# Two transformer layers on one core: the gates of the modulation formed in four column groups

## The edit

The gates are formed like the other parts, in four groups of 32 partitions; ScalarE copies all 128 partitions, and a further product with the selector of ones (`sum_row`) adds the four groups into 4 rows of the same bank. VectorE reads the row from PSUM instead of SBUF. The first gate of layer 0 is made one step later (after `mod_columns(0, 3)`), the second at u = 3 instead of u = 1. Waits keep the banks, and the buffer `h32[:, 1]`, which holds the signs and later the sums, until the gates are made.

```diff
         def mod_used(at):
             l, q = at // MOD_CH, at % MOD_CH
-            return (gate_row_done, 2 * l + (1 if q == 2 else 2)) if q in (2, 5) else \
+            return (gate_summed, 2 * l + (1 if q == 2 else 2)) if q in (2, 5) else \
                 (mod_turned, cols_count(l, q) + 1)
...
-                rows = TILE if is_gate(at) else P
-                a_.activation(mod_row_of(at)[0:rows], ps[0:rows, MOD_BANK[at], :], ACT.Copy).then_inc(row_ev, 1)
+                a_.activation(mod_row_of(at), ps[:, MOD_BANK[at], :], ACT.Copy).then_inc(row_ev, 1)
...
             def take_sums(group):
                 b, q = group // 4, group % 4
+                if group == 0:
+                    act.wait_ge(gate_row_done, 2)
...
             def make_gate(l, w):
                 at = MOD_CH * l + (2, 5)[w]
-                dve.wait_ge(row_ev, at + 1)
+                dve.wait_ge(gate_summed, 2 * l + w + 1)
...
-                row = mod_row_of(at)[0:B]
+                row = ps[0:B, MOD_BANK[at], :]
...
-            make_gate(0, 0)
             dve.wait_ge(wqkv_lo_done, 2)
             mod_columns(0, 3)
+            make_gate(0, 0)
...
                     mod_columns(0, 4)
+                if u == 3:
                     make_gate(0, 1)
...
                 for k in range(KC):
                     c, w = silu_c[:, k, :], wmod_of(at)[:, k, :]
-                    if is_gate(at):
-                        ins = t_.matmul(ps[0:TILE, MOD_BANK[at], :], c, w, start=k == 0, stop=k == KC - 1)
-                    else:
-                        ins = t_.matmul(ps[k * TILE:(k + 1) * TILE, MOD_BANK[at], :], c, w, start=True, stop=True)
+                    ins = t_.matmul(ps[k * TILE:(k + 1) * TILE, MOD_BANK[at], :], c, w, start=True, stop=True)
...
+            def sum_row(at):
+                pe.wait_ge(row_ev, at + 1)
+                t_.matmul(ps[0:B, MOD_BANK[at], :], tile_sum[:], mod_row_of(at), start=True,
+                          stop=True).then_inc(gate_summed, 1)
...
             def turn_sums(group):
                 pe.wait_ge(sums_ev, group + 1)
+                if group == 0:
+                    pe.wait_ge(gate_row_done, 2)
...
             turn_row(3)
+            sum_row(2)
...
             for u in range(B * UNITS):
+                if u == 1:
+                    pe.wait_ge(gate_row_done, 1)
                 score(u)
...
                 if u == 2:
+                    sum_row(5)
                     pe.wait_ge(mod_cols, 4)
-                    pe.wait_ge(row_ev, 6)
...
             turn_row(MOD_CH + 3)
+            sum_row(MOD_CH + 2)
...
             fold(4)
             fold(5)
+            sum_row(MOD_CH + 5)
...
             query(0)
+            pe.wait_ge(gate_row_done, 4)
             for n in range(2 * H1):
```

More of the change, by code:

```diff
@@ L352, in build @@
         mod_cols = sem("mod_cols")
+        gate_summed = sem("gate_summed")
         gate_row_done = sem("gate_row_done")
```

## What the kernel has to compute

```python
x = L0_attn_x                                    # [4, 256, 512]
mod = (_silu(L0_c) @ L0_wmod).reshape(4, 6, 1, -1)       # [4,512] @ [512,3072]
sa, ca, ga, sb, cb, gb = (mod[:, i] for i in range(6))
ga = (2 * (ga >= 0) - 1) * jnp.maximum(jnp.abs(ga), 0.25)
gb = (2 * (gb >= 0) - 1) * jnp.maximum(jnp.abs(gb), 0.25)
h = _layernorm(x) * (1 + ca) + sa
x = x + ga * attention(h)                        # 32 heads of 16, 8 kv heads, causal
h = _layernorm(x) * (1 + cb) + sb
x = x + gb * experts(h)                          # top 2 of 16, and a shared one
# layer 1: its own mod, linear attention over a memory, then a dense ffn of 1376
```

## The kernel as it stood

| | |
|---|---|
| time, median of 3 | 828.03 us |
| profiled execution, its time / its span | 827.67 us / 825.9 us |
| PE busy | 746.9 us (90%) |
| DVE / ACT / POOL busy | 420.9 / 391.4 / 378.8 us |
| chain that ended last, by engine | PE 41%, DVE 6%, POOL 4%, ACT 1% |
| granted TensorE clock, mean | 0.971 |

### Its profile

One profiled execution on the slowest core, in us unless ns is written; L12 is line 12 of the kernel. 1 busy time (PEld: TensorE's weight loads), 2 busy tenths in 40 slices (PEclk: granted clock), 3 DMA queues, 4 the chain that ended last, 5 costly groups with the idle time before them and its releaser, 6 DMA issues.

```text
span 825.9 us, 12463 instructions
## 1 busy us (share of the span) xinstructions
PE 746.9 (90%) x4378; PEld 575.4 (70%) x4378; DVE 420.9 (51%) x796; ACT 391.4 (47%) x997; POOL 378.8 (46%) x293
## 2 busy tenths in 40 slices
PE   4687999999879999899999994899999999999996
PEld 2445777868657778776666632778888778887885
DVE  2517677676775847622111129796986642122013
ACT  2356797897891445123444433345445333242421
POOL 2424141513230465432222147867677567665652
PEclk9978999999999999899999997799999999999999
DMA  8334130020401334259956764542223212324221
GB/s 353 133 105 131 48 113 18 23 106 2 155 1 61 119 115 191 85 192 346 384 179 210 244 243 147 160 144 77 77 89 115 77 69 85 115 77 166 76 90 52
DMA packets 35244, 106.81 MB, mean 129 GB/s; under 512 B 5024, under 2 KB 6048, under 8 KB 31472
## 3 DMA queue, kind: packets, MB, share of 16 engines
q1 hardware_dynamic: 24656, 81.37, 27.7%
q0 software_dynamic: 3760, 12.32, 5.1%
q10 hardware_dynamic: 6768, 12.32, 4.0%
HBM read 89.45 MB, written 16.55 MB: 128 GB/s over the span
## 4 chain that ended last, share of the span: by engine, by line
PE 41%; DVE 6%; POOL 4%; issue 2%; ACT 1%; DMA 0%; POOLq 0%; DVEq 0%; ACTq 0%
PE ps L1706 10%; PE ps L1708 9%; PE ps L1707 9%; PE ps L2106 7%; PE ps L2120 3%; PE ps L2094 1%; POOL pair_row L807 1%; PE ps L2199 1%; DVE wmod L1640 1%; POOL w_lo L702 1%; DVE x L1645 1%; DVE xn L1370 1%; POOL act_lo L737 1%; DVE x L1377 1%; PE ps L1962 1%
## 5 line engine op out<-in xcount | busy, mean ns | idle before, releaser
L1706 PE MATMUL ps<-act_hi,w_hi 128*128 128x512 f32 x304 | 121.8, 401 | 7.5 <-POOL act_lo L737 3.6
L1708 PE MATMUL ps<-act_hi,w_lo 128*128 128x512 f32 x304 | 119.5, 393 | 0.0
L1707 PE MATMUL ps<-act_lo,w_hi 128*128 128x512 f32 x304 | 119.5, 393 | 0.0
L975 ACT ACTIVATE probs<-ps,less_max 128x128 f32<-128x128 f32 (+1 forms) x256 | 105.2, 451 | 19.9 <-DVE less_max L1307 19.3
L702 POOL TENSOR_TENSOR w_lo<-w_in,w_hi 128x1024 fp32r<-128x1024 f32 (+1 forms) x46 | 98.0, 2130 | 27.6 <-ACT w_hi L857 27.5
L743 POOL TENSOR_TENSOR inner_lo<-inner,inner_hi 128x512 fp32r<-128x512 f32 x46 | 61.0, 1325 | 102.8 <-ACT inner_hi L1075 102.7
L1307 DVE TENSOR_REDUCE less_max<-ps 128x2 f32<-128x512 f32 (+1 forms) x96 | 61.9, 686 | 61.4 <-PE ps L1828 61.4
L1075 ACT ACTIVATE inner_hi<-inner 128x512 fp32r<-128x512 f32 x46 | 28.9, 628 | 132.2 <-PE ps L1708 80.5
L1706 PE MATMUL ps<-w_hi,inner_hi 128*128 128x512 f32 x184 | 75.1, 408 | 5.1 <-POOL inner_lo L743 2.5
L1423 DVE SCALAR_TENSOR_TENSOR inner<-ps,scales,silu 128x512 f32<-128x512 f32 x22 | 16.5, 750 | 117.1 <-PE ps L1708 95.5
L1708 PE MATMUL ps<-w_hi,inner_lo 128*128 128x512 f32 x184 | 73.0, 397 | 0.0
(11 more groups left out here) (222 smaller groups left out, 1470.5 us busy)
## 6 DMA issues: line engine op xcount, KB each, us to landing
w_expert<-in_experts SPq DMA_DIRECT2D x16, 768.0 KB, 7.4
w_in<-in_dense SPq DMA_DIRECT2D x22, 512.0 KB, 3.6
wmod<-in_wmod SPq DMA_DIRECT2D x8, 1024.0 KB, 9.2
wmod<-in_heads_wo SPq DMA_DIRECT2D x8, 1024.0 KB, 4.8
slot_rows<-xn ACTq DMA_DIRECT2D x31, 256.0 KB, 4.0
w_in<-in_dense SPq DMA_DIRECT2D x22, 256.0 KB, 2.6
w_in<-in_shared SPq DMA_DIRECT2D x8, 512.0 KB, 5.0
gates<-gates_d SPq DMA_DIRECT2D x4, 1024.0 KB, 4.9
```

Source lines behind the costliest of these rows:

```text
L975: ins = a_.activation(probs[:, slot, cols], ps[:, slot, cols], ACT.Exp, bias=less_max[:, slot, p:p + 1], accum_out=prob_sums[:, sum_of(u % ...
L1706: t_.matmul(out, w[0], xs[0], start=first, stop=False)
L1707: t_.matmul(out, w[0], xs[1], start=False, stop=False)
L1708: return t_.matmul(out, w[1], xs[0], start=False, stop=last)
```

## Measured

Faster: a run takes 0.9% less time than it did.

The kernel with the change takes 822.26 us (median of 6 runs, 819.88 to 823.58); beside it on the same chip the kernel before takes 829.64 us (median of 6, 826.99 to 831.82). The ratio is 0.991, with a 95% interval of 0.9881 to 0.9939: 5.1 to 9.9 us saved. The profiled execution took 822.87 us, with a span of 821.1 us.

A forecast was written before the change was run, and what follows sets the result against it. The prediction took TensorE in layer 0 to be the bound, except for its idle wait at the second gate. Its terms, 2.6 + 3.0 - 1.8 + 3.3 = 7.1 us, taken as 7, gave 821.0 us, range 815.5 to 825.5.

The forecast's parts named there:

- The place of the second gate: Layer 0, second gate made at u = 3: TensorE's idle time before the next scores falls from 5.3 to 2 us, 3.3 gained.
- The row from PSUM keeps the gate's steps free of GpSimd: Second gate on VectorE: with its row from PSUM, fewer steps held up by GpSimd's SBUF work; no size of its own.
- The second gate's product: Layer 0, on TensorE's path: the product falls from 4.89 us to about 1.94, 3.0 us off; its further product costs 0.9.
- The first gate: Layer 0, on TensorE's path: the product falls from 3.62 us to about 1.06, 2.6 us off; its further product costs 0.9.
- Layer 1: Before layer 1's first query TensorE waits 3.59 us for GpSimd's act_lo, so shorter gates only lengthen a wait: 0 gained.
- Nearly all kept.: Whole kernel: of the summed 7.1 us nearly all stays to the end, as TensorE is the bound behind it; 7 taken.

## Afterwards

### Why the prediction was right, and where its steps were not

It forecast 821.0 us from 828.03, 7 us sooner; measured are 822.26 us beside 829.64 us for the kernel before, 7.4 us sooner (ratio 0.991, interval 0.9881 to 0.9939, or 5.1 to 9.9 us). The main cause is the new place of the second gate of layer 0: with the kernel before changed in this alone, the gate made at u = 3 instead of u = 1, the time was 825.09 us beside 829.49, ratio 0.9943 (0.992 to 0.9965). The rest comes from the column groups. All four gates in columns with the second one left at u = 1 gave 824.80 us, ratio 0.995 (0.9926 to 0.9975); but no part of them gave it alone: the first gate 1.0000, the second at u = 1 1.0012, layer 1's two 1.0006. In the traces it is the second gate's shorter product that gains time; what it is worth in the whole time is not shown.

That the number came out so near is partly luck. One term of 1.7 us was worth nothing, a gain of the clock was left out, and the two profiled executions are only 4.8 us apart: 3.9 us gained from the first to the second scores and 3.2 us from there to the sixth, 0.9 us lost ahead of them and 1.4 us behind them.

- **The place of the second gate** (forecast: 5.3 us of idle time become 2, 3.3 us gained). Right in the place and in the total, not in how it is made up. TensorE's wait of 5.33 us became waits of 1.35, 0.97 and 1.16 us at three places, 3.5 us and not 2; with the gate put back to u = 1 the wait was 6.34 us. Moving the gate alone took 3.8 us off the way from the second to the sixth scores (20.51 to 16.75 us), of which only 1.6 us are idle time. The other 2.1 us are busy time, which the prediction had at nothing: the granted clock there was 1.00 instead of 0.83, as it did not fall behind the long wait. Nor is the long wait the gate's four steps alone: with only the first gate in columns the steps of the second took 3.4 us instead of 5.3, and TensorE still waited 5.21 us, as a small step of VectorE just ahead of them (128x8) had taken 2.33 us instead of 0.17 beside GpSimd.
- **The row from PSUM keeps the gate's steps free of GpSimd.** True of the steps that read it, but of little worth. At u = 1 the steps that read PSUM took 0.67 us each beside GpSimd, but the two with operands in SBUF alone took 2.32 and 1.63 us: 5.4 us for the gate, as before (5.3). At u = 3 GpSimd's act_lo had ended, at 72.08 us, when the first step with operands in SBUF alone began, at 72.24, and the gate took 2.5 us; with the row in SBUF at the same place it took 3.2 us. So the source is worth 0.6 us at the new place and nothing at the old one. The Trainium skill, page "SBUF — State Buffer", section "Who interferes with whom", says that a VectorE instruction with two inputs in SBUF, or in one of its two-port modes, shares a port with GpSimd, and one with a single SBUF input outside these modes doesn't. The trace agrees: the step with one input in PSUM and one in SBUF ran in 0.67 us beside GpSimd's head sums, and the next two waited.
- **The second gate's product** (forecast: 4.89 us become 1.94, 3.0 us off). Right in size. The stretch from the first to the second scores took 9.40 to 9.57 us in the three traces with no gate of layer 0 in columns and 6.44 and 6.85 us in the two with the second in columns but not the first: 2.6 to 3.1 us off. With the first gate in columns too it was 8.35 us without the second and 5.65 and 6.09 us with it: 2.3 to 2.7 us off. That the change itself shows 3.9 us has the first gate in it: in its trace the clock was back at its upper level (2.4 GHz) before parts 4 and 5 had ended, and they took 2.67 us together, against 3.46 us with the first gate left as it was. The Trainium skill, page "TensorE: Matmul & The Clock Gate", section "Packing small matmuls — row/col tiling", gives 2.38 times for three column groups side by side; the four groups here bring 3.62 us down to 1.06, 3.4 times.
- **The first gate** (forecast: 2.6 us off, 0.9 us for the sum, 1.7 us gained). This step failed. The product did shrink to 1.06 us, but the first gate alone in columns gave 829.54 us, ratio 1.0000 (0.9981 to 1.0018), and the change without it 824.13 us, ratio 0.9923, not to be told from the change. The prediction took TensorE to run through nearly without gaps around this gate. Behind it that was not so: from 42 to 52 us of the kernel before it was busy in 7.02 of 10 us, waiting for ScalarE's stacks, and the clock fell there in every trace. With the first gate alone in columns it fell some 5 us sooner than in the kernel before, the sum took 1.87 us instead of 0.9, and what was gained by 42 us was gone at the first scores. From the start of this gate's product to the first scores the traces take 19.15, 19.02 and 17.50 us with it in columns and 18.64 to 18.69 us, once 19.97, without: no steady gain. In the one of 17.50 us the sum ran at the upper clock, in 1.02 us. Why the clock held longer in that execution stays open.
- **Layer 1** (forecast: 0, as TensorE waits for GpSimd before the first query). Confirmed: layer 1's gates alone in columns gave 1.0006 (0.9974 to 1.0038), and with the change the wait went from 3.59 to 3.76 us.
- **"Nearly all kept."** Half right. 6.1 us of the lead were there at the routing of the tokens, 4.8 us at the end of the profiled execution. The product of the routing took 7.08 us instead of 5.42, at a lower granted clock:

Stretches of the kernel before, then of the change (columns as above):

```profile
330.00:340.00 10.00, 6.81 (x40) 5.88 (x38) 9.42 (x13) 2.13 (x3) 1.94 (x2) 0.93 0.29 92
...
340.00:350.00 10.00, 10.00 (x39) 8.46 (x39) 4.08 (x4) 1.57 (x3) 8.74 (x6) 0.73 0.22 65
```

```profile
330.00:340.00 10.00, 9.49 (x38) 8.98 (x39) 5.74 (x10) 0.63 (x1) 5.34 (x3) 0.50 0.05 16
...
340.00:350.00 10.00, 10.00 (x45) 8.19 (x44) 1.14 (x2) 2.02 (x4) 4.68 (x5) 0.99 0.50 159
```

Before, the granted clock is 0.93 in the first ten microseconds and 0.73 in the next; with the change it is 0.50, the lower level of 1.2 GHz, all through the first, in which that product lies. So a lead of a few microseconds can grow or shrink by one where the clock falls. A larger difference arises in layer 1 at one addition on VectorE, and it is not between the kernel before and the change, which both met it in its short form (2.20 us). From layer 1's first query to the end their traces and those of three other variants take 308.6 or 308.7 us; three variants met the addition at 6.7 us and take 312.5 to 313.1 us. The second gate's columns alone at u = 1 are one of these: 2.8 us ahead of the kernel before at the routing and 2.2 us at the first query, they end 2.0 us behind it. How often each form comes up in the untraced runs was not measured, so that this explains their median, ratio 1.0012, is argued and not shown. Nor does it explain the spread within a kernel's times. Of the kernel before, 21 timed runs have spans of 825.4 to 831.4 us, and their mean granted clocks go with them: 0.971 and 0.972 in the three shortest, 0.965 and 0.966 in the four longest. An estimate from these numbers: a mean clock lower by 0.007 is 11.6 us more at the lower level, which would cost TensorE, where it is the bound, half of it, 5.8 us, about the whole spread of 6.0. With the second gate's columns alone, four runs at the same mean clock, 0.968, span 824.7 to 830.6 us, so there something else adds.

### What to carry to other kernels

Look where a short side job sits in a pipeline that is just filling. Here, with one piece of work queued for TensorE, 5 us of VectorE time cost 5 us of TensorE time and 2 us more by the clock behind it; two steps later the same job cost about 1 us a step. Before you count a shorter product as time gained, look at the stretch behind it: the first gate's 2.6 us lay ahead of a stretch in which TensorE alternates with ScalarE and its clock falls (busy in 7.0 of 10 us), and they were worth nothing that could be measured. And judge small gains by several kernels that carry the same part, since what follows can turn a lead of 2.8 us into none.

### What the runs showed of the hardware

An addition of two SBUF tensors (128x1024) on VectorE took 1.2 us alone, 2.2 us when it started just behind a GpSimd split (a subtraction that forms the low part of a number), and 6.7 us when it started 0.6 us ahead of one, while GpSimd issued its last gather. In the long form it ended only after four GpSimd instructions of 1.3 us each, which kept their own length; in the other order GpSimd's next instruction stretched to 2.25 us and the two took turns. All eight traces follow this, five with 2.2 us and three with 6.7 us. The three are those in which VectorE was ready soonest after the first query of layer 1 began, 6.6 to 6.8 us against 7.6 to 7.7, and in which that query's products came off the lower clock soonest (after 3.1 to 4.0 us, against 5.2 to 5.7). From the query's start to the end of the program the three took 312.5 to 313.1 us and the five 308.6 or 308.7: in these traces an earlier rise of TensorE's clock went with an end some 4 us later. The same section of the Trainium skill's page "SBUF — State Buffer" says that the order of issue decides who waits. In the traces the order does decide the outcome, but not for whoever started first: the addition that began 0.6 us ahead of the split was the one that waited, with a gather of GpSimd already under way, and the wait lasted beyond one instruction.
